# Two expert results per token: one row for each, or one row that both are added into by the scatter

### Which function is being tuned?

```python
probs = softmax(mla_out @ router_w + router_b)
topw, topi = top_k(probs, 2)
topw = topw / (topw.sum(-1, keepdims=True) + 1e-08)
combine = sum(one_hot(topi, E) * topw[..., None], axis=-2)
h1 = gelu(einsum('bsd,edf->ebsf', mla_out, w1) + b1)
h2 = einsum('ebsf,efd->ebsd', h1, w2) + b2
moe_out = einsum('bse,ebsd->bsd', combine, h2)
ffn = hs + 0.3 * moe_out
x = x + gb * ffn
```

### What does the change do?

The buffer in HBM has one row per token, and 512 spare rows for padding. It is filled with zeros by a second large transfer on the ScalarE queue, right behind the blank rows of the sorted buffer. Both experts' results go to the same row, and the indirect DMA adds to what is there. Since two tiles may add to one row, GpSimd waits, before the first transfer of each tile, until all four of the tile before have landed. The final stage loads one row per token (4 MB and not 8) and has two VectorE operations a tile in place of three.

```diff
-        self.ys = dram("ys", [2 * TOK + SLOTS, E], F32)
+        self.ys = dram("ys", [TOK + TILE, E], F32)
...
+        act.dma_start(pr.ys[0:TOK, :].rearrange("(p n) (c h) -> p (n c) h", p=P, h=P),
+                      pr.blank[:, 0:P].unsqueeze(1).broadcast_to([P, TOK // P * EC, P])).then_inc(pr.blank_out, 16)
...
-            pool.iota(spare[:], [[P, BLK]], base=2 * TOK, channel_multiplier=1,
+            pool.iota(spare[:], [[P, BLK]], base=TOK, channel_multiplier=1,
...
-            pool.iota(row[:, :, P], [[P, NB]], base=TOK, channel_multiplier=1,
+            pool.iota(row[:, :, P], [[P, NB]], base=0, channel_multiplier=1,
...
-            pool.wait_ge(pr.blank_out, 16)
+            pool.wait_ge(pr.blank_out, 32)
...
             for i in range(TILES):
-                for y_of, first in ((y1, 0), (y2, TOK)):
-                    sp.dma_start(y_of[i], rows_of(pr.ys[first:first + TOK, :], i)).then_inc(pair_in[i], 16)
+                sp.dma_start(total[:, i], rows_of(pr.ys[0:TOK, :], i)).then_inc(total_in[i], 16)
...
                 for s in range(BLK):
                     if s == 0:
                         pool.wait_ge(meta.sem, meta.after(j, "to"))
+                        if j > 0:
+                            k = (j - 1) % 2
+                            pool.wait_ge(y_out[k].sem, y_out[k].at((j - 1) // 2, 16 * BLK))
                     pool.wait_ge(y_ready.sem, y_ready.at(j, s + 1))
                     pool.indirect_dma_start(out=pr.ys, out_offset=bass.IndirectOffsetOnAxis(ap=to[j % 3][:, s:s + 1], axis=0),
-                                            in_=y[j % 2][:, s, :], in_offset=None).then_inc(y_out[j % 2].sem, 16)
+                                            in_=y[j % 2][:, s, :], in_offset=None, compute_op=ALU.add).then_inc(y_out[j % 2].sem, 16)
...
-                dve.scalar_tensor_tensor(out=away[:], in0=mine[:], scalar=-float(TOK), in1=row[k][:, :, P],
-                                         op0=ALU.mult, op1=ALU.add).then_inc(meta.sem, 1)
-                dve.wait_ge(meta.sem, meta.after(j, "away"))
                 if j > 2:
                     dve.wait_ge(y_out[(j - 3) % 2].sem, y_out[(j - 3) % 2].at((j - 3) // 2, 16 * BLK))
-                dve.scalar_tensor_tensor(out=to[k][:], in0=spare[:], scalar=float(j * TILE), in1=away[:],
-                                         op0=ALU.add, op1=ALU.min).then_inc(meta.sem, 1)
+                dve.tensor_tensor(to[k][:], row[k][:, :, P], spare[:], ALU.min).then_inc(meta.sem, 1)
...
             for i in range(TILES):
-                dve.wait_ge(pair_in[i], 32)
-                dve.tensor_tensor(y2[i], y2[i], y1[i], ALU.add).then_inc(done.sem, 1)
-                dve.wait_ge(done.sem, done.after(i, "sum"))
-                dve.tensor_tensor(y2[i], y2[i], gate[:, i // TPB, :].unsqueeze(1).broadcast_to([P, BLK, E]), ALU.mult).then_inc(done.sem, 1)
+                dve.wait_ge(total_in[i], 16)
+                dve.tensor_tensor(total[:, i], total[:, i], gate[:, i // TPB, :].unsqueeze(1).broadcast_to([P, BLK, E]), ALU.mult).then_inc(done.sem, 1)
                 dve.wait_ge(done.sem, done.after(i, "gate"))
-                dve.tensor_tensor(y1[i], y2[i], base[i][:], ALU.add).then_inc(done.sem, 1)
+                dve.tensor_tensor(total[:, i], total[:, i], base[i][:], ALU.add).then_inc(done.sem, 1)
```

More of the change, by code:

```diff
@@ L2018, in experts @@
     mine = sb("p6_mine", [P, BLK])
-    away = sb("p6_away", [P, BLK])
     share = [sb(f"p6_share{k}", [P, BLK]) for k in range(3)]
@@ L2025, in experts @@
     base = [sb(f"p6_base{i}", [P, BLK, E]) for i in range(TILES)]
-    pair = [place.over(old, f"p6_pair{n}", [P, TILES // 2, 2, BLK, E], F32) for n, old in enumerate(("p6_weights", "p6_hidden"))]
-    y1, y2 = [[pair[i % 2][:, i // 2, c] for i in range(TILES)] for c in range(2)]
+    total = place.over("p6_weights", "p6_total", [P, TILES, BLK, E], F32)
     xbank = pr.bank[:, 0, :]
@@ L2044, in experts @@
     y_ready = pr.counter("p6_y_ready", BLK)
-    meta = pr.steps("p6_meta", ("mine", "other", "share", "away", "to"))
+    meta = pr.steps("p6_meta", ("mine", "other", "share", "to"))
     y_out = [pr.counter(f"p6_y_out{k}", 16 * BLK) for k in range(2)]
     end_in = pr.sem("p6_end_in")
-    pair_in = [pr.sem(f"p6_pair_in{i}") for i in range(TILES)]
-    done = pr.steps("p6_done", ("sum", "gate", "base"))
+    total_in = [pr.sem(f"p6_total_in{i}") for i in range(TILES)]
+    done = pr.steps("p6_done", ("gate", "base"))
     stored = pr.sem("p6_stored")
@@ L2061, in store @@
             sp.wait_ge(done.sem, done.after(i, "base"))
-            sp.dma_start(rows_of(a["out"].rearrange("b s e -> (b s) e"), i), y1[i]).then_inc(stored, 16)
+            sp.dma_start(rows_of(a["out"].rearrange("b s e -> (b s) e"), i), total[:, i]).then_inc(stored, 16)
         @block.sync
```

### What did one profiled run look like?

The page is one execution under the profiler, slowest core; times in us unless marked ns, Lnnn a source line. Parts: engine busy times, 40 slices in busy tenths (PEclk is TensorE's granted clock), DMA queues, the critical chain, the costliest instruction groups (busy, mean ns, idle before and its releaser), DMA issues.

```text
span 1806.3 us, 33273 instructions
## 1 busy us (share of the span) xinstructions
PE 1558.0 (86%) x12278; PEld 704.4 (39%) x12278; DVE 1383.6 (77%) x2362; ACT 1157.7 (64%) x1760; POOL 294.1 (16%) x321
## 2 busy tenths in 40 slices
PE   6878989999999989899999999899899861899990
PEld 2333444545445367511222222122222211788880
DVE  5888868888888357699999998999899712455556
ACT  2551656666676724427888887787788870687870
POOL 2332220000000012040000000300030014244440
PEclk8895989999999999998999999999999995899995
DMA  3449993232231356642111211211121007487767
GB/s 110 124 125 300 301 264 75 54 76 61 68 73 27 109 169 215 181 174 63 30 36 42 52 29 29 52 53 31 29 52 33 8 21 272 135 261 249 235 214 293
DMA packets 217360, 213.41 MB, mean 118 GB/s; under 512 B 93731, under 2 KB 175673, under 8 KB 213237
## 3 DMA queue, kind: packets, MB, share of 16 engines
q1 hardware_dynamic: 174956, 164.74, 31.6%
q0 software_dynamic: 8768, 28.98, 4.3%
q10 hardware_dynamic: 33480, 17.62, 4.2%
HBM read 124.99 MB, written 85.74 MB: 117 GB/s over the span
## 4 chain that ended last, share of the span: by engine, by line
PE 39%; DVE 30%; DMA 9%; issue 6%; SPq 3%; ACT 2%; POOL 2%; DVEq 0%; ACTq 0%; POOLq 0%
DVE a_peak L927 19%; PE bank L1088 12%; PE bank L1041 11%; PE bank L1002 7%; DMA ys<-p_y,p_to 6%; DVE a_peak L929 5%; ACT a_prob L894 1%; PE bank L2250 1%; SPq L771 1%; PE bank L1807 1%; POOL ys L2114 1%; DMA a_Q<-a_top_lo 1%; PE bank L1009 1%; PE bank L1809 1%; POOL xs L1739 1%
## 5 line engine op out<-in xcount | busy, mean ns | idle before, releaser
L894 ACT ACTIVATE a_prob<-bank 128x512 f32<-128x512 f32 (+3 forms) x1152 | 824.0, 764 | 306.2 <-PE bank L1049 150.7
L927 DVE TENSOR_REDUCE a_peak<-bank 128x2 f32<-128x1024 f32 x512 | 603.1, 1219 | 48.4 <-PE bank L1002 39.6
L1041 PE MATMUL bank<-a_Q,a_K 50*128 50x512 bf16 (+7 forms) x2560 | 498.9, 352 | 37.4 <-ACT a_prob L894 14.9
L1002 PE MATMUL bank<-a_K,a_Q 48*128 48x512 bf16 (+3 forms) x1792 | 466.0, 371 | 42.7 <-DVE a_peak L927 18.9
L1088 PE MATMUL bank<-a_prob,a_V 128*9 128x512 f32 (+4 forms) x3584 | 433.9, 556 | 4.6 <-ACT a_out L884 3.2
L929 DVE TENSOR_REDUCE a_peak<-bank 128x1 f32<-128x512 f32 (+3 forms) x768 | 377.4, 551 | 76.0 <-PE bank L1009 46.4
L1041 PEld LDWEIGHTS bank<-a_Q,a_K 50*128 50x128 bf16 (+1 forms) x2560 | 153.5, 94 | 394.9 <-ACT a_prob L894 303.1
L1002 PEld LDWEIGHTS bank<-a_K,a_Q 48*128 48x128 bf16 x1792 | 112.4, 94 | 285.5 <-DVE a_peak L929 125.5
L2250 PE MATMUL bank<-p_weights,p_hidden 128*128 128x512 f32 x368 | 134.2, 398 | 0.8 <-DVE p_hidden L2185 0.8
L1739 POOL DMA_INDIRECT xs<-p_row,p_slot x64 | 61.6, 962 | 409.0 <-DVE p_carry L1730 390.7
L2114 POOL DMA_INDIRECT ys<-p_y,p_to x92 | 96.3, 1047 | 139.4 <-DVE p_y L2193 124.7
(11 more groups left out here) (249 smaller groups left out, 1445.1 us busy)
## 6 DMA issues: line engine op xcount, KB each, us to landing
p_weights<-wcat SPq DMA_DIRECT2D x23, 1536.0 KB
xs<-blank ACTq DMA_DIRECT2D x1, 17160.0 KB, 134.6
q<-p_part SPq DMA_DIRECT2D x24, 384.0 KB, 3.2
p_x<-in_L_attn_x SPq DMA_DIRECT2D x16, 512.0 KB, 6.0
wcat<-pre_cut POOLq DMA_DIRECT2D x8, 1024.0 KB, 9.5
p_pair<-ys SPq DMA_DIRECT2D x16, 512.0 KB, 10.3
a_Q<-q SPq DMA_DIRECT2D x96, 64.0 KB
a_Q<-q SPq DMA_DIRECT2D x32, 192.0 KB
```

The lines of the kernel that those rows point to most:

```text
L894: act.activation(prob[s % 2][:, items[0]:items[-1] + 1, off:], scores[:, at:at + len(items), off:], ACT.Exp, scale=scale).then_inc(exp_don ...
L927: dve.tensor_reduce(peak[:, :, l, i, c], look[:, at:at + 2, 0:n], AX.X, ALU.max).then_inc(look_read.sem, 1)
L1002: mm = pe.matmul(look[:, bank[r], 0:n], Q[g][0][rows, l, i * P:(i + 1) * P], K[g][0][rows, l % KL, c * TILE:c * TILE + n], start=True, sto ...
L1041: mm = pe.matmul(scores[:, bank[x], off:], K[g][e][rows, x // 2 % KL, kb * P:(kb + 1) * P], Q[g][e][rows, x // 2, t * TILE + off:(t + 1) * ...
```

### How fast was the old version?

| what | value |
|---|---|
| time, median of 3 runs | 1811.14 us (1804.67 to 1815.94) |
| time of the profiled execution | 1808.13 us |
| span of its core | 1806.3 us |
| TensorE clock granted, mean | 0.94 |
| PE busy | 1558.0 us (86%) |
| DVE busy | 1383.6 us (77%) |
| ACT busy | 1157.7 us (64%) |
| POOL busy | 294.1 us (16%) |
| chain that ended last, whole span | PE 39%, DVE 30%, DMA 9%, of it `ys<-p_y,p_to` 6% |
| first and last result transfer issued | 1554.9 and 1766.7 us |

### What happened to the run time?

New time over old: 1.0508, so slower.

| | kernel before | changed kernel |
|---|---|---|
| time, median | 1810.31 us (1804.67 to 1815.94, 4 runs) | 1902.24 us (1900.01 to 1904.80, 4 runs) |
| ratio | 1 | 1.0508, interval 1.0471 to 1.0546 |
| span of the profiled execution | 1806.3 us | 1898.2 us |
| first result transfer issued | 1554.9 us | 1616.9 us |
| last result transfer issued | 1766.7 us | 1868.6 us |

The changed kernel is slower by 92 us, and the two issue times split that without a remainder. Everything ahead of the expert stage takes 62.0 us more. The expert stage, from first to last issue, takes 251.7 us where it took 211.8, 39.9 more. From the last issue to the end it is 29.6 us where it was 39.6, 10.0 less. The sum, 62.0 + 39.9 - 10.0, is the 91.9 us between the spans.

The account below looks back on a forecast made before the run. It took the expert stage's tile loop through the result transfers' landing, 9.87 us a tile, as the bound. 1811 + 31 + 26 - 9 + 2 = 1861 us; with part of the relief 1856 us likeliest, range 1824 to 1900.

Parts of the forecast that it names:

- 57 us for the expert stage: Expert stage: 31 us for the second wait in the tile loop plus 26 us for the adding transfers, over 22 tiles.
- the zero fill is 32 us more of DMA traffic while the first attention computes: 2 us: First attention: the fill, a quarter of the 134.6 us transfer, runs while attention computes and costs 2 us.
- 31 us for the order: Expert stage: all four transfers follow the landing, so the fourth starts 1.4 us later per tile, about 31 us over 22.
- 26 us for the addition's landing: Expert stage: reading each row before writing adds an estimated 1 to 1.5 us per landing, some 26 us over 22 tiles.
- the 4.3 forecast: Expert stage: at a pitch of 1.46 us the fourth transfer starts about 4.3 us after the landing, not 2.9.
- a little back: Expert stage: a longer period leaves weight loads more room, which may lower the sum from 1861 to 1856 us.
- The way to the other side: Expert stage: landings shorten by 2 us a tile and the addition is free, 1791 us; faster by over 1% given 0.05.
- Forecast 9 us less: Final stage: one of three VectorE operations per tile goes, 8 x 1.15 us on its chain, 9 us saved.

### Why was the prediction wrong?

It forecast 1856 us in a range of 1824 to 1900. The direction was right; the measured 1902.24 us lies outside, because one term was too small by a factor of 30 and another, 57 us for the expert stage, too large by two fifths.

**The step that failed: "the zero fill is 32 us more of DMA traffic while the first attention computes: 2 us".** It cost 62 us, and it is the main cause of the measured 92. The bytes themselves did cost next to nothing: with the same bytes and the small fill in front, the expert stage began at 1552.1 us, and at 1554.9 in the kernel before. But the prediction priced the transfer by its bytes alone and did not ask which engine issues it. ScalarE issues it, right behind a transfer of 17 MB, and ScalarE was held in the issue for 108.16 us, until 5.4 us before the first one had landed (242.4 against 247.8 us). The page of the kernel before showed that the attention needs ScalarE at 169.15 us, after a gap of 32.57 us. The late start was 74.8 us there and 62 at the expert stage. Nearly all of the difference comes back early in the attention: a matmul that starts at 271.17 us in the kernel before starts at 334.34 in the changed one, 63.2 later. Up to there the kernel before still had its fill running (until 270.8 us), TensorE waited 7.6 us for loads (5.9 the longest), and its granted clock was 0.92 from 169 to 206 us and 0.87 from 206 to 244; in the changed kernel TensorE waited for no load in this part, and the clock was 0.89 from 244 to 275 us and 1.00 (2.4 GHz) after. How much each of these gives back was not isolated. With the same two fills in the other order the kernel took 1840.69 us and not 1902.24. With the fill alone added to the kernel before it took 1883.26 us.

The Trainium skill, in "Perfetto Trace Analysis", section "DMA Instruction — HWDGE (DVE, Sync)", says that the sequencer is free only when all descriptors of its transfer have been generated, and that the time the profile gives for the issue covers the wait for the generator and the generating. The second issue fits that, if the generator was still busy with the first fill: it took 108.16 us and ended shortly before the first fill had landed. The first issue does not fit: by that rule 17 MB should have held ScalarE too, and its issue took 0.42 us. The measurement decides: here the transfer behind was held, and not the large one in front. What in the queue it waited for, no run here shows.

**The expert stage: right loop, wrong sizes.** The forecast was 31 us for the order (1.4 a tile) and 26 us for the addition's landing, less some relief. Measured: 39.9 us for both, 1.49 us a tile.
- That GpSimd's wait puts all four transfers behind the landing of the tile before was right. But the fourth then starts 6.58 us after the row numbers, which VectorE writes as soon as the landing has come, and not the 4.3 forecast, as an adding transfer follows the last one after 1.86 to 2.15 us and not 1.46. This stretching of the issue was not in the sum.
- That the addition lands 1 to 1.5 us later was wrong under load. With the addition alone put into the kernel before the landing took 6.6 to 6.7 us against 6.6. In quiet, with no weight load beside it, the last transfer of the changed kernel landed after 3.71 us against 2.40, and 0.6 of the 1.3 us between them is its longer issue.
- That a longer period makes landings shorter was treated as "a little back". It was 2.2 us a tile: 10.99 - 6.58 = 4.4 us of landing, where it was 6.6. The way to the other side that the prediction named (landings 2 us shorter a tile, 1791 us in all) had this size right, but not the longer issue that outweighs it.

With GpSimd's wait alone added to the kernel before it took 1820.51 us (ratio 1.0053), 0.45 us a tile. The addition alone cost 0.66 us a tile, and both together 1.49. They reinforce each other: without the wait one longer issue lies between the landing and the fourth transfer, 0.6 us in all (2.90 to 3.50); with it there are three, 2.0 us (4.55 to 6.59), of which the shorter landing gives 1.0 back (5.38 to 4.41).

Why the landings shorten is argued from the timelines and not isolated. In the kernel before, a tile's fourth transfer is issued 1.8 us after a weight load of 1.5 MB (1694.25 and 1696.03), in the changed one 7.9 us after (1686.32 and 1694.23). Over 18 tiles the landing goes with this distance: the median distance is 1.8 us in the kernel before, 4.0 with the wait alone and 7.2 in the changed kernel, and the mean landing 6.60, 5.38 and 4.41 us. Within the changed kernel too, the two tiles at 4.7 us landed after 6.0 us, and the eight at 7.3 us or more after 3.7 to 3.8. The addition alone is the exception: a distance of 3.3 us, and still 6.64, 0.6 of which is its longer issue.

**The final stage: right.** Forecast 9 us less, measured 10.0. VectorE's chain takes 19.2 us where it took 29.3, for each of eight tiles has one operation fewer, and that one takes 1.24 us. The last result transfer lands 1.3 us later than before, and from there to the first operation it is 1.2 us less (3.6 against 4.8), with one load to wait for and not two; these two cancel.

**Was the wait needed?** The Trainium skill, in "DMA: Bandwidth & Descriptors", section "Rules for kernel authors", says that an adding transfer reads its destination and writes it later, and that another write which lands between is lost, so one must wait for the earlier transfer. No run here tried it without the wait on shared rows. Even with the fills reordered the change is 1.7% slower than two separate rows (ratio 1.0174, interval 1.0131 to 1.0216): the 38 us more of the expert stage outweigh the 10 us saved in the final one.

### What carries over to other kernels?

Ask of each added transfer who issues it and what stands in front of it on that queue: a small one behind a large one can hold a computing engine for nearly the whole of the large one, so issue the small one first (1840.69 us here and not 1902.24). To issue it from an engine that is idle is another way, which no run here tried. Where tiles are chained through the landing of their transfers, count how many issues lie between one landing and the transfer that sets the next; a slower issue costs that many times. An addition in the transfer pays only if the work it saves at the end is more than this.

### What was not expected of the hardware?

- The hold does not depend on the size of the transfer that is held. Behind 17 MB, an issue of 4 MB took 108.16 us (109.54 with the fill alone), and one of 20 MB took 112.50 us; behind 4 MB, one of 17 MB took 24.85 us. It ended 2 to 6 us before the transfer ahead had landed (158.6 against 160.8 us in the last case). Nor is every transfer held that has others in front of it: in the final stage of the changed kernel SyncE issued eight loads of 512 KB one behind another, the last before the first had landed, and none took more than 0.49 us to issue (ns min/median/max, first and last start):

```profile
L2101 SPq DMA_DIRECT2D p_total<-ys x8: 348/441/494, 1872.3 to 1875.7; - x8
```

  How much must lie ahead before an issue is held, no run here shows.
- An adding indirect transfer of 128 rows of 1 KB takes 1.56 us on GpSimd where a plain one takes 0.96, and the queue carries twice the packets for the same bytes. The software queue on the page of the changed kernel (packets, MB, share of the DMA engines), which had 8768 packets before:

```profile
q0 software_dynamic: 17600, 28.98, 7.0%
```
